# Low half of q by TensorE with minus the identity, copied out by ScalarE, in an attention and mixture-of-experts kernel

## The chip, the cores and the metric

One NeuronCore of a Trainium2 chip. The metric is the device time of one execution in microseconds; a comparison takes the median of several. The names used here: TensorE (PE in the profile; PEld is its weight load), VectorE (DVE), ScalarE (ACT), GpSimd (POOL), SyncE (SP, which here only issues DMAs).

## What is computed

The input is x of shape (32, 256, 128), float32. First differential attention with 16 heads of size 8, then a mixture of 8 experts of which each token takes 2, plus a shared expert; each with its residual and a layer norm. The part that the change touches is the first step of the attention:

```python
q1 = heads(q1_w, hs); q2 = heads(q2_w, hs)
k1 = heads(k1_w, hs); k2 = heads(k2_w, hs)
v = heads(v_w, 2 * hs)
att1 = jnp.einsum('bhqd,bhkd->bhqk', q1, k1) * scale
att2 = jnp.einsum('bhqd,bhkd->bhqk', q2, k2) * scale
att1 = softmax(where(causal, att1, -inf)); att2 = ...
att = att1 - lam * att2
y = jnp.einsum('bhqk,bhkd->bhqd', att, v)
```

## The kernel before, in words

The attention takes most of the time up to 874 us of the span, the experts the rest. The attention handles one batch element n of 256 tokens after another in `for i in range(B + 4)`, each iteration cut into 12 slots. The four compute engines and SyncE run the same double loop, each with its own list of what it does in slot s of iteration i. The order on an engine is thus written out by hand, and an engine takes its instructions strictly in that order; semaphores tie the engines together. An iteration is a software pipeline: while element i has its row maxima taken, element i-1 has its exponentials, i-2 its last sums, i-3 its output projection, i-4 its norm, and the projections for element i+1 and the transposed x of element i+2 are made.

Matrix products are made in reduced float32 (`float32r`) with operands split in two: a high half, the value rounded by a copy to that type, and a low half, the value minus the high one. A product is high x high + high x low + low x high (`product3`). So the projected q and k (128 x 512 each, in PSUM banks `y_bank` and `n_bank`) are turned into `part_hi[j]` and `part_lo[j]` (j = 0 for q, 1 for k), and SyncE spreads these with DMAs into the stacks `q_stack` and `k_stack` from which the scores are computed in iteration i+1:

- TensorE: `project(i+1, 0)` (q) at the end of slot 4, `project(i+1, 1)` (k) at the end of slot 5, each 6 matmuls of 256 columns (L918 to L920).
- ScalarE: `high_part` (L597, the copy at L601), q in slot 4, k in slot 5, behind that slot's exponential (L640). Around them: `square_den` (L629) and `normalize` (L655) in slot 4, `copy_x1` (L662) in slot 5, `save_x1` (L667) and `high_x` (L595) in slot 6.
- VectorE: `low_part` (L787, the subtraction at L789), q ahead of the maxima of slot 5, k ahead of those of slot 6; both read the same bank as the high copy and wait for it. Then the maxima (L805), the variance of y (L828) and `low_x` (L785) in slots 6 and 7. In every fourth iteration (i = 8, 12, ... 28) VectorE also runs the `choose` steps of the routing in some slots, in the next one (i = 9, 13, ... 29) `place_records` and `name_slots` in slots 4 and 5.
- SyncE: `spread_high(q)`, `spread_low(q)`, `spread_high(k)`, `spread_low(k)` in this order (L408 to L422), in slot 5.

`scores(n, s)` (L959) computes the scores for the maxima of element n and for the exponentials of element n-1; it waits for the first maximum of the slot before and for the exponential of the slot before. In slot 7 TensorE runs, behind `scores`, `gate` (L1100), `shift` (transposes of the maxima, L1021) and `transpose_heads` (L1070), which waits for `low_x` because it writes the bank that `low_x` reads; ScalarE copies its result out (L635) ahead of the exponential of slot 8.

Other users of the bank `y_bank`: `attend` (slots 8 to 2) and `turn_x1` (L1092, slot 6) wait for the low half of q to be read out of it.

Of the kernel before, what the change touches and what calls it, by code (L numbers as in the profile page):

```python
# [10 lines left out]
P = 128  # L11
# [223 lines left out]
def attention(nc, sb, sem, banks, ident, bias, route, t):  # L235
# [17 lines left out]
    ident_bf = sb("ident_bf", [P, P], BF16)  # L253
    causal = sb("causal", [P, P], BF16)
# [74 lines left out]
    part_done = sem("part_done")  # L329
# [49 lines left out]
    def wait(eng, s, value):  # L379
        if value > 0:  # L380
            eng.wait_ge(s, value)
# [11 lines left out]
    with blk as block:  # L393

        @block.sync
        def _(sp):
# [20 lines left out]
            def spread_low(n, j):  # L417

                sp.wait_ge(part_done, 2 * n + j + 1)
                wait(sp, exp_ready, 2 * SLOTS * (n - 3))  # L420
                stack, r = (q_stack, k_stack)[j][n % 4], (1, 2)[j]
                sp.dma_start(stack[r:P:4].bitcast(F32), part_lo[j][:].bitcast(F32)).then_inc(stack_in[j][n % 4], 16)  # L422
# [54 lines left out]
        def _(pool):  # L477
# [11 lines left out]
            nc.gpsimd.tensor_copy(ident_bf[:], ident[:]).then_inc(consts_ready, 1)  # L489
            route.set_up_pool(pool)  # L490
# [92 lines left out]
        def _(act):  # L583
# [18 lines left out]

            def save_v(n):
                act.wait_ge(v_ready, n + 1)
                wait(act, y_ready, QUADS * (n - 3))
                nc.scalar.activation(v_aug[n % 4][:, :, :, 0:DV],
                                     n_bank.rearrange("p (t h d) -> p t h d", t=NQT, d=DV),
                                     ACT.Copy).then_inc(v_saved, 1)
# [65 lines left out]
            high_part(0, 1)  # L674
            high_x(1)
            for i in range(2, 4):
                fill_stack(i)
            for i in range(B + 4):
                for s in range(SLOTS):
# [22 lines left out]
                    if s == 5 and live(i + 1):  # L702
                        high_part(i + 1, 1)
                    if s == 4 and live(i - 4):
                        normalize(i - 4)
# [22 lines left out]
        def _(dve):  # L728
# [58 lines left out]
            def low_part(n, j):  # L787
                dve.wait_ge(part_hi_done, 2 * n + j + 1)
                nc.vector.tensor_sub(part_lo[j][:], (y_bank, n_bank)[j], part_hi[j][:]).then_inc(part_done, 1)  # L789
# [71 lines left out]
            low_part(0, 0)  # L861
            low_part(0, 1)
            low_x(1)
            for i in range(B + 4):
                for s in range(SLOTS):
                    if s == 5 and live(i + 1):
                        low_part(i + 1, 0)
                    if s == 6 and live(i + 1):
                        low_part(i + 1, 1)
# [43 lines left out]
        def _(pe):  # L913
# [18 lines left out]
            def project(n, j):  # L932

                if j == 0:
                    pe.wait_ge(xT_saved, n + 1)
                    if n == 0:
                        pe.wait_ge(w_ready, 1)
                    wait(pe, y_saved, QUADS * (n - 2))
                else:
                    pe.wait_ge(v_saved, n + 1)  # L940
                dst = (y_bank, n_bank)[j]
                for m in range(2):
                    last = product3(dst[:, m * T:(m + 1) * T], w_hi[:, 2 * j + m, :], w_lo[:, 2 * j + m, :],
                                    xT_hi[:], xT_lo[:], m == 0)
                last.then_inc(part_ready, 1)

            def values(n):
# [3 lines left out]
                if n == 1:  # L951
                    pe.wait_ge(part_done, 2 * n)
# [58 lines left out]
            def shift(n, o):  # L1011

                pe.wait_ge(max_done, 2 * (SLOTS * n + 6 * (o + 1)))
                if o == 0:
                    wait(pe, part_done, 2 * upto(n + 1))
# [9 lines left out]
            def attend(n, g):  # L1025
# [3 lines left out]
                if g == 0:  # L1029
# [4 lines left out]
                    wait(pe, part_done, 2 * upto(n + 2) - 1)  # L1034
# [51 lines left out]
            def turn_x1(n):  # L1086
                pe.wait_ge(x1_done, n + 1)
                wait(pe, part_done, 2 * upto(n + 5) - 1)
# [21 lines left out]
            pe.wait_ge(consts_ready, 1)  # L1110
# [3 lines left out]
            project(0, 1)  # L1114
            turn_x(1)
            for i in range(B + 4):
                for s in range(SLOTS):
# [16 lines left out]
                    if s == 5 and live(i + 1):  # L1134
                        project(i + 1, 1)
                    if s == 4 and route_at(i) is not None:
# [559 lines left out]
```

## Time and profile before

| | |
|---|---|
| median of 3 runs | 1415.35 us (1414.19 to 1417.13) |
| the profiled execution | 1407.9 us, of which span 1406.2 us |
| TensorE matmul busy | 1219.7 us, 87% of the span |
| VectorE busy | 1066.5 us, 76% |
| ScalarE busy | 950.0 us, 68% |
| GpSimd busy | 899.9 us, 64% |
| mean granted TensorE clock | 0.946 of full speed |
| VectorE, maxima (L805) | 768 of 683 ns, 492.9 us |
| ScalarE, exponentials (L640) | 384 of 1022 ns, 392.5 us |

The table is read as follows: a busy share is an average over the attention and the experts. TensorE's busy time includes time in which matmuls wait in the array for one another. What matters for one edit is not the share but the place: the timeline of one iteration shows which engine's operation was the last to arrive at each wait.

### The profile page before, as it was taken

The page shows a single profiled execution, that of the slowest core. Times are in us where ns is not written, and L with a number is a line of the kernel's source. Part 1 is how long each engine was busy: PE and PEld are TensorE (multiplying, and loading weights), DVE is VectorE, ACT ScalarE, POOL GpSimd, SP SyncE. Part 2 cuts the span into 40 slices and gives each one's busy share as a digit, 9 for nine tenths or more (in the row PEclk, how much of TensorE's full clock was granted, in tenths as well). Part 3 has the DMA queues.
Part 4 walks back from the last instruction along what each step waited for, and adds up shares of the span by engine and source line. Part 5 has one row for each costly group of instructions (what it writes and reads, how often), then busy time and mean ns, then how long its engine had stood idle before and what let it go on. Part 6 is the DMA issues. An engine that isn't in the chain of part 4 may idle for free. (4 is left out here: it accounts for less than half of the span.)

```text
span 1406.2 us, 31205 instructions
## 1 busy us (share of the span) xinstructions
PE 1219.7 (87%) x10601; PEld 815.4 (58%) x10601; DVE 1066.5 (76%) x2409; ACT 950.0 (68%) x1484; POOL 899.9 (64%) x1446
## 2 busy tenths in 40 slices
PE   5889999899899989999898998843799999999874
PEld 3455556555555555555565555532577777777652
DVE  4677888878977988978988888423776667667897
ACT  1366777667766776767767667523588877888776
POOL 0256676688679678778778768763325555555576
PEclk9999999899999999999999999766899999999988
DMA  4312322332333224133223312013636666663453
GB/s 153 104 51 85 126 93 74 109 122 76 111 116 109 76 100 144 63 112 128 98 85 117 105 63 74 17 34 104 228 109 227 232 233 226 221 226 121 140 163 103
DMA packets 112229, 171.49 MB, mean 122 GB/s; under 512 B 13157, under 2 KB 61207, under 8 KB 106954
## 3 DMA queue, kind: packets, MB, share of 16 engines
q1 hardware_dynamic: 100554, 149.42, 31.1%
q0 software_dynamic: 9088, 16.94, 3.6%
q10 hardware_dynamic: 2432, 3.15, 0.6%
q8 instruction: 87, 1.43, 0.4%
q14 instruction: 68, 0.56, 0.1%
HBM read 78.83 MB, written 38.97 MB: 84 GB/s over the span
## 5 line engine op out<-in xcount | busy, mean ns | idle before, releaser
L805 DVE TENSOR_REDUCE maxima<-pair 128x2 f32<-128x512 f32 (+1 forms) x768 | 492.9, 683 | 127.7 <-PE pair L1008 126.6
L640 ACT ACTIVATE probs<-pair 128x1024 f32<-128x1024 f32 x384 | 392.5, 1022 | 109.3 <-PE pair L997 106.7
L505 POOL TENSOR_SCALAR_AFFINE_SELECT probs<-probs 128x512 f32<-128x512 f32 (+1 forms) x384 | 300.7, 791 | 190.4 <-ACT probs L640 188.2
L989 PE MATMUL pair<-k_stack,q_stack 31*128 31x256 f32 (+1 forms) x2048 | 223.4, 314 | 76.5 <-DVE maxima L805 48.6
L989 PEld LDWEIGHTS pair<-k_stack,q_stack 31*128 31x128 f32 x2048 | 153.3, 192 | 182.3 <-DVE maxima L805 130.1
L1404 POOL DMA_INDIRECT y_dram<-y_row,xin x156 | 153.7, 985 | 153.3 <-DVE y_row L1550 109.3
L1585 DVE TENSOR_TENSOR h_lo<-h,h_hi 128x512 fp32r<-128x512 f32 x220 | 164.3, 750 | 86.1 <-ACT h_hi L1467 86.0
L997 PE MATMUL pair<-q_stack,k_stack 32*128 32x128 f32 (+1 forms) x2048 | 222.9, 316 | 3.7 <-ACT probs L640 3.6
L1048 PE MATMUL pair<-probs,v_aug 128*32 128x512 f32 (+1 forms) x2048 | 205.7, 522 | 0.0
L1008 PE MATMUL pair<-causal,ident_bf 128*128 128x256 bf16 (+1 forms) x768 | 185.8, 325 | 0.0
L624 ACT ACTIVATE y_sb<-pair 128x512 f32<-128x512 f32 x128 | 76.5, 598 | 121.6 <-PE pair L1048 120.9
L130 POOL DMA_INDIRECT xs_dram<-rec,slot_i x128 | 129.2, 1009 | 41.9 <-issue 28.6
L997 PEld LDWEIGHTS pair<-q_stack,k_stack 32*128 32x128 f32 x2048 | 150.9, 193 | 7.8 <-ACT probs L640 4.5
L1467 ACT ACTIVATE h_hi<-h 128x512 fp32r<-128x512 f32 x220 | 139.0, 632 | 7.0
L1048 PEld LDWEIGHTS pair<-probs,v_aug 128*32 128x32 f32 x2048 | 55.5, 113 | 120.7 <-issue 111.7
L1464 ACT ACTIVATE h<-pair,bias_block 128x512 f32<-128x512 f32 x156 | 106.1, 680 | 0.1
L1438 ACT ACTIVATE x_hi<-pair 128x512 fp32r<-128x512 f32 x55 | 32.9, 599 | 85.0 <-PE pair L1623 85.0
L1059 PE MATMUL pair<-ident,y_sb 128*128 128x128 f32 x512 | 80.3, 280 | 2.1 <-ACT y_sb L624 2.0
L1614 PE MATMUL pair<-h_hi,w_block 128*128 128x512 f32 x156 | 65.7, 421 | 4.6
L1059 PEld LDWEIGHTS pair<-ident,y_sb 128*128 128x128 f32 x512 | 56.5, 141 | 21.5 <-ACT y_sb L624 10.5
L1614 PE MATMUL pair<-x_hi,w_block 128*128 128x512 f32 x156 | 68.4, 438 | 0.0
L1008 PEld LDWEIGHTS pair<-causal,ident_bf 128*128 128x128 bf16 x768 | 44.1, 98 | 37.7 <-issue 2.9
(205 smaller groups left out, 2388.8 us busy)
## 6 DMA issues: line engine op xcount, KB each, us to landing
w_block<-w_dram SPq DMA_DIRECT2D x39, 1024.0 KB, 5.0
q_stack<-part_hi SPq DMA_DIRECT2D x64, 256.0 KB, 2.7
k_stack<-part_hi SPq DMA_DIRECT2D x64, 256.0 KB, 3.0
xin<-xs_dram SPq DMA_DIRECT2D x39, 260.0 KB, 4.7
q_stack<-part_lo SPq DMA_DIRECT2D x32, 256.0 KB, 3.4
k_stack<-part_lo SPq DMA_DIRECT2D x32, 256.0 KB, 3.6
w_block<-y_dram SPq DMA_DIRECT2D x16, 512.0 KB, 4.2
w_dram<-fw_hi SPq DMA_DIRECT2D x9, 512.0 KB, 3.2
```

Source lines behind the costliest of these rows:

```text
L505: nc.gpsimd.affine_select(out=v, in_=v, compare_op=ALU.is_ge, fill=0.0, base=0, pattern=[[0, v.shape[1]], [1, P]], channel_multiplier=-1). ...
L640: nc.scalar.activation(probs[s // 6][:, s % 6].rearrange("p b q -> p (b q)"), exp_pair[:].rearrange("p b q -> p (b q)"), ACT.Exp, scale=SC ...
L805: nc.vector.reduce_max(dst, src, AX.X).then_inc(max_done, 1)
L989: mm(max_bank[(c + b) % 3][:, a * w:(a + 1) * w], q[r, g, at:at + P], k[r, g, m * T:m * T + w], start=(a == 0), stop=False, skip_group_che ...
L997: last = mm(exp_pair[:, b, a * w:(a + 1) * w], k[r, g, at:at + P], q[r, g, at:(m + 1) * T], start=(a == 0), stop=(a == (3 if both else 1)) ...
L1008: mm(dst, ident_bf[:], causal[:].unsqueeze(1).broadcast_to([P, dst.shape[1], P]), start=False, stop=True, skip_group_check=True).then_inc( ...
L1048: last = mm(dst, v_aug[n % 4][:, kt, 4 * g + u, :], rhs, start=(kt == 0), stop=(kt == 1))
L1059: last = nc.tensor.transpose(m_bank[:, k * P:(k + 1) * P], y_sb[g % 2][:, k * P:(k + 1) * P], ident[:])
L1404: nc.gpsimd.indirect_dma_start(y_dram[:], bass.IndirectOffsetOnAxis(ap=x[:, k, C:C + 1].bitcast(I32), axis=0), y_row[b % 2][:, k, :], None ...
L1467: nc.scalar.activation(h_hi[c % 4][:], h[c % 4][:], ACT.Copy).then_inc(hi_done, 1)
L1585: nc.vector.tensor_sub(h_lo[c % 4][:], h[c % 4][:], h_hi[c % 4][:]).then_inc(lo_done, 1)
L1614: mm(dst, a_lo, b_hi, start=first, stop=False)
```

## The change

The low half of q is no longer a subtraction on VectorE. TensorE adds minus the high half to the bank that holds q, by one matmul of 512 columns with minus the identity as weights (`take_high`, in slot 5 behind the k projection), so that the bank then holds the low half. ScalarE copies it out (`low_q`, in slot 5 behind the high half of k). k keeps its subtraction on VectorE (`low_k`). The semaphore `part_done`, which counted both low halves, becomes `q_part_done` and `k_part_done`, and each wait takes the one that it needs; `part_left` tells ScalarE that the matmul is done. Minus the identity is made once by GpSimd, and TensorE's first work waits for it.

```diff
+    minus_ident = sb("minus_ident", [P, P], F32R)
...
-    part_done = sem("part_done")
+    part_left = sem("part_left")
+    q_part_done = sem("q_part_done")
+    k_part_done = sem("k_part_done")
...
-                sp.wait_ge(part_done, 2 * n + j + 1)
+                sp.wait_ge((q_part_done, k_part_done)[j], n + 1)
...
+            nc.gpsimd.tensor_scalar(minus_ident[:], ident[:], -1.0, None, ALU.mult).then_inc(consts_ready, 1)
...
+            def low_q(n):
+                act.wait_ge(part_left, n + 1)
+                nc.scalar.activation(part_lo[0][:], y_bank, ACT.Copy).then_inc(q_part_done, 1)
+
...
             high_part(0, 1)
+            low_q(0)
             high_x(1)
...
                     if s == 5 and live(i + 1):
                         high_part(i + 1, 1)
+                        low_q(i + 1)
...
-            def low_part(n, j):
-                dve.wait_ge(part_hi_done, 2 * n + j + 1)
-                nc.vector.tensor_sub(part_lo[j][:], (y_bank, n_bank)[j], part_hi[j][:]).then_inc(part_done, 1)
+            def low_k(n):
+                dve.wait_ge(part_hi_done, 2 * n + 2)
+                nc.vector.tensor_sub(part_lo[1][:], n_bank, part_hi[1][:]).then_inc(k_part_done, 1)
...
-            low_part(0, 0)
-            low_part(0, 1)
+            low_k(0)
             low_x(1)
             for i in range(B + 4):
                 for s in range(SLOTS):
-                    if s == 5 and live(i + 1):
-                        low_part(i + 1, 0)
                     if s == 6 and live(i + 1):
-                        low_part(i + 1, 1)
+                        low_k(i + 1)
...
+            def take_high(n):
+
+                pe.wait_ge(part_hi_done, 2 * n + 1)
+                mm(y_bank, minus_ident[:], part_hi[0][:], start=False, stop=True, skip_group_check=True
+                   ).then_inc(part_left, 1)
+
...
-                    wait(pe, part_done, 2 * upto(n + 1))
+                    wait(pe, k_part_done, upto(n + 1))
...
-                    wait(pe, part_done, 2 * upto(n + 2) - 1)
+                    wait(pe, q_part_done, upto(n + 2))
...
-                wait(pe, part_done, 2 * upto(n + 5) - 1)
+                wait(pe, q_part_done, upto(n + 5))
...
-            pe.wait_ge(consts_ready, 1)
+            pe.wait_ge(consts_ready, 2)
             turn_x(0)
             project(0, 0)
             values(0)
             project(0, 1)
+            take_high(0)
             turn_x(1)
...
                     if s == 5 and live(i + 1):
                         project(i + 1, 1)
+                        take_high(i + 1)
```

## Rows read from the trace of the kernel before

**Rows 1.** The page, costliest groups: line, engine, out<-in, count | busy us, mean ns | idle.
```profile
L1614 PE MATMUL pair<-h_hi,w_block 128*128 128x512 f32 x156 | 65.7, 421 | 4.6
```

**Rows 2.** Waits, 27 to 874 us: who waited for whom, us, times, longest.
```profile
PE pair L1070 <- DVE xT_lo L785: 9.7, 24, 1.4
```

**Rows 3.** Windows of iterations 19, 17, 21: us, busy by engine, PEclk, DMA, GB/s.
```profile
545.04:571.24 26.20, 24.09 (x277) 15.28 (x275) 22.65 (x55) 18.85 (x30) 22.73 (x42) 1.00 0.34 111
490.15:518.47 28.32, 25.83 (x286) 16.14 (x284) 22.94 (x57) 19.88 (x32) 21.41 (x38) 0.94 0.24 84
597.88:627.29 29.41, 27.21 (x286) 17.25 (x284) 22.95 (x57) 18.96 (x30) 22.68 (x42) 0.88 0.34 117
```

**Rows 4.** Timeline, ScalarE, plain iteration 19: start us, us, instruction [idle before].
```profile
546.38 0.60 ACT L601 ACTIVATE part_hi<-pair 128x512 fp32r<-128x512 f32 x1 [0.33 <-PE pair L920]
...
547.79 1.01 ACT L640 ACTIVATE probs<-pair 128x1024 f32<-128x1024 f32 x1
...
548.70 0.59 ACT L601 ACTIVATE part_hi<-pair 128x512 fp32r<-128x512 f32 x1
...
549.18 0.42 ACT L662 ACTIVATE rec<-rec 128x256 f32<-128x256 f32 x1
...
549.52 1.02 ACT L640 ACTIVATE probs<-pair 128x1024 f32<-128x1024 f32 x1
...
550.71 0.39 ACT L595 ACTIVATE xT_hi<-pair 128x256 fp32r<-128x256 f32 x1
```

**Rows 5.** Timeline, VectorE, the same stretch.
```profile
549.32 0.69 DVE L789 TENSOR_TENSOR part_lo<-pair,part_hi 128x512 fp32r<-128x512 f32 x1 [0.42 <-ACT part_hi L601]
...
551.12 0.68 DVE L828 TENSOR_REDUCE y_var<-y_sq 128x32 f32<-128x512 f32 x1
...
551.72 0.42 DVE L785 TENSOR_TENSOR xT_lo<-pair,xT_hi 128x256 fp32r<-128x256 f32 x1
```

**Rows 6.** Timeline, TensorE matmuls, the same stretch.
```profile
548.95 0.35 PE L989 MATMUL pair<-k_stack,q_stack 31*128 31x256 f32 x1 [0.77 <-DVE maxima L805]
...
549.61 0.38 PE L929 MATMUL pair<-ident,x_in 128*128 128x128 f32 x2
...
549.83 0.38 PE L1092 MATMUL pair<-ident,rec 128*128 128x128 f32 x2
...
550.69 0.35 PE L989 MATMUL pair<-k_stack,q_stack 31*128 31x256 f32 x1 [0.48 <-DVE maxima L805]
...
551.73 0.38 PE L1021 MATMUL pair<-ident,maxima 128*16 128x128 f32 x2
...
552.39 0.63 PE L1070 MATMUL pair<-ident,y_out 128*128 128x128 f32 x4 [0.28 <-DVE xT_lo L785]
```

**Rows 7.** Timeline, choosing iteration 20, three engines.
```profile
574.90 0.59 ACT L601 ACTIVATE part_hi<-pair 128x512 fp32r<-128x512 f32 x1
...
575.48 0.38 PE L989 MATMUL pair<-k_stack,q_stack 31*128 31x256 f32 x1 [1.11 <-DVE maxima L805]
...
575.94 0.68 DVE L789 TENSOR_TENSOR part_lo<-pair,part_hi 128x512 fp32r<-128x512 f32 x1
...
576.07 1.02 ACT L640 ACTIVATE probs<-pair 128x1024 f32<-128x1024 f32 x1 [0.28 <-PE pair L997]
...
577.27 0.38 PE L989 MATMUL pair<-k_stack,q_stack 31*128 31x256 f32 x1 [0.52 <-DVE maxima L805]
...
579.00 0.63 PE L1070 MATMUL pair<-ident,y_out 128*128 128x128 f32 x4 [0.31 <-DVE xT_lo L785]
```

**Rows 8.** Timeline, naming iteration 21, ScalarE and TensorE.
```profile
602.35 1.02 ACT L640 ACTIVATE probs<-pair 128x1024 f32<-128x1024 f32 x1
...
604.27 0.53 PE L989 MATMUL pair<-k_stack,q_stack 31*128 31x256 f32 x1 [1.23 <-DVE maxima L805]
```

**Rows 9.** Timeline, the start, SyncE's DMA issues and TensorE.
```profile
11.38 0.62 SPq L422 DMA_DIRECT2D q_stack<-part_lo  x1
...
20.14 0.80 PE L989 MATMUL pair<-k_stack,q_stack 31*128 31x256 f32 x4 [6.13 <-DMA k_stack<-part_lo]
```

More of the change, by code:

```diff
@@ L938, in project @@
                     wait(pe, y_saved, QUADS * (n - 2))
+                    if n == 1:
+                        pe.wait_ge(q_part_done, n)
                 else:
@@ L951, in values @@
                 if n == 1:
-                    pe.wait_ge(part_done, 2 * n)
+                    pe.wait_ge(k_part_done, n)
                 wait(pe, shift_saved, 2 * (n - 1))
```

## The prediction, made before the changed kernel was run

> **What bounds the kernel now.** I read the page first, for the engines' shares and what a large matmul lasts [rows 1], then the waits of the attention stage, then the lengths of whole iterations, and last the timeline of three iterations, engine by engine. In the loop `for i in range(B + 4)` no single engine is the bound. TensorE, ScalarE and VectorE hand each other one slot at a time: the scores of slot s wait for the exponential and for the first maximum of slot s-1. So a part that is added or removed counts only where its engine's chain arrives last. The change touches slots 5 to 7. The wait that closes them is TensorE at L1070 (heads) for `xT_lo`: it is named 24 times in the stage [rows 2].
>
> Three kinds of iteration have to be kept apart, because VectorE carries different routing work in slots 4 and 5. *Plain* ones: 19 of the 31 in which a q part is made. *Choosing* ones (i = 8, 12, ... 28), with the choose steps ahead of the low part: 6. *Naming* ones (i = 9, 13, ... 29), with the slots' places and names: 6. A plain one lasts 26.20 us [rows 3]. All times below are of i = 19, 20 and 21, one of each kind.
>
> **A plain iteration, ScalarE** [rows 4]. From the high half of q (546.38) to the exponential of slot 6 (549.52, ends 550.54) ScalarE never rests. The high half of k starts at 548.70 and the next operation at 549.18, so a 128x512 copy takes 0.48 us of a full queue, although it lasts 0.60. **VectorE** [rows 5] by contrast rests in this stretch, 0.42 us before the low half of k, which starts at 549.32, 0.03 after the high half of k has ended (548.70 + 0.59 = 549.29). **TensorE** [rows 6] rests 0.77 us before the scores of slot 6 and 0.48 us before those of slot 7. The rows name the maxima for both. The first is really ScalarE: the exponential of slot 5 ends at 547.79 + 1.01 = 548.80 [rows 4] and the scores follow at 548.95 [rows 6]; so is the second, 550.54 to 550.69. An exponential's end therefore reaches TensorE after 0.15 us.
>
> **The change, part by part.**
> 1. *Removed: the subtraction of q's low half on VectorE*, 32 x 0.69 us [rows 5]. In a plain iteration this gives nothing: the next fixed point on VectorE is the low half of k, which waits for ScalarE [rows 5], and ScalarE's work ahead of that is unchanged.
> 2. *Added: one 128x512 matmul* behind the k projection. The trace of before has none in this place. Its bounds are 0, where it fills idle time, and the 0.42 us that a whole 128x512 matmul lasts [rows 1]. I take 0: what hides it is the 0.77 us (1.11 in a choosing iteration) for which TensorE rests right behind it [rows 6, 7]. Without that cover it would cost up to 0.42. Its own wait, for the high half of q, was met at 546.38 + 0.60 = 546.98 [rows 4], over a microsecond before. Behind it are queued the scores of slot 6.
> 3. *Added: the copy of the low half on ScalarE*, behind the high half of k: 0.48 us of a queue that is full. It pushes `copy_x1`, the exponential of slot 6 (549.52 to about 550.01), `save_x1` and the high half of x (550.71 + 0.49 = 551.20, ends 551.59) [rows 4]. Who waits for them? The scores of slot 7 move from 550.69 to about 551.18. The low half of x on VectorE starts at 551.72, not because of ScalarE but because y's variance runs until 551.80 [rows 5]; 551.59 + 0.03 is still ahead of it by 0.10. So L1070 stays at 552.39 as far as VectorE goes. On TensorE the scores, the gate and the transposes of the maxima stand before L1070. The last of these start at 551.73, and two such transposes take 0.22 us of the queue (549.61 to 549.83), so the work takes 551.73 + 0.22 - 550.69 = 1.26 us [rows 6]; moved, it ends at 551.18 + 1.26 = 552.44, 0.05 behind 552.39. Bounds: 0, and the full 0.49 if the margin of 0.10 at `xT_lo` fails. I take 0.05. Cost: 19 x 0.05 = +1.0 us.
> 4. *Moved: the wait of the q stack's low DMA* from VectorE's subtraction to ScalarE's copy. On SyncE the two k spreads of high half and the low one of k are queued behind it. The stack is wanted only by the next iteration's first scores, half an iteration later: 0 in the loop. The reuse of the bank by `turn_x1` (L1092) now waits for the copy: it would end at 549.18 + 0.60 = 549.78 [rows 4], and L1092 starts at 549.83 [rows 6]: 0, inside the 0.05 above.
> 5. *The start.* There the first scores do wait for the last k DMA, 6.13 us [rows 9]. Before, q's low DMA had been issued ahead of k's high half; now the low copy (0.48 us, or the whole 0.60) and that DMA's issue (0.62 us [rows 9]) stand between it and the k spreads: 1.1 to 1.2 us, and 0 if the DMAs share their way. I take +1.1. Minus the identity on GpSimd is made long before the weights are there: 0.
> 6. *Choosing iterations* [rows 7]. Here VectorE is late: its second low part starts at 575.94 although the high half of k ended at 574.90 + 0.59 = 575.49. With the first one gone it starts at 575.52, 0.42 earlier, and with it the variance, the low half of x and L1070 (579.00). ScalarE: in a full queue the exponential of slot 6 starts 0.82 us behind the high half of k (548.70 to 549.52 [rows 4]); with the new copy 1.31, so 574.90 + 1.31 = 576.21 in place of 576.07, before which it rested. The slot-7 scores follow at 576.21 + 1.02 + 0.15 = 577.38 (577.27 before), and TensorE's own work reaches L1070 at 577.38 + 1.26 = 578.64, behind VectorE's 579.00 - 0.42 = 578.58. Gain 0.36 each, 6 x 0.36 = -2.2 us.
> 7. *Naming iterations* [rows 8]. TensorE rests 1.23 us before the slot-7 scores, for VectorE. VectorE would be up to 0.6 us earlier; but the slot-6 exponential moves from 602.35 to 602.84, ends 603.86, and TensorE can follow at 604.01 instead of 604.27. ScalarE takes over as the bound, and 0.26 is left: 6 x 0.26 = -1.6 us.
>
> Sum without the clock: 1.0 + 1.1 - 2.2 - 1.6 = -1.7 us.
>
> **The clock.** The naming iterations have a price beside their wait. i = 17 lasts 28.32 us at a mean granted clock of 0.94, i = 21 29.41 us at 0.88, against 26.20 at 1.00 [rows 3]. In i = 21 the scores right behind the 1.23 us wait last 0.53 us instead of the 0.35 of a plain iteration [rows 6, 8]: the clock has gone to 1.2 GHz. All six naming iterations have such a fall (they last 28.3 to 29.4 us). Of the excess about 0.75 us is VectorE's delay itself (1.23 against 0.48), so a fall costs 28.32 - 26.20 - 0.75 = 1.4 us, a double one 2.5, and the six (i = 21 and 25 double) 4 x 1.4 + 2 x 2.5 = 10.6 us. The change shortens the wait ahead of them (1.23 to 0.97) and puts a matmul into the one before. That speaks for fewer falls. Against it, the wait before slot 7 of the plain iterations doubles (0.48 to 0.97). I count one fall less on balance: -1.9 us.
>
> Forecast: -1.7 - 1.9 = -3.6 us. The profiled execution took 1407.9 us, 0.5% under the median of 1415.35; the sum is made on the former and carried over unchanged: 1411.7 us.
>
> **The rivals.**
> *A. The falls of the naming iterations all go.* For: the shorter wait, the added work. Against: 0.97 us is still a long rest, and 0.26 is a small part of it. -1.7 - 10.6 = -12.3, 1403.0 us. The Trainium skill, "TensorE: Matmul & The Clock Gate", section "What's actually happening", says that throttled is the default and activity releases it; by that, added matmuls could pay for themselves. The trace agrees only in that the falls follow long rests.
> *B. Slower, by new falls.* Plain iterations now rest 0.97 us before slot 7. For: as long as what will precede the falls in a naming one. Against: the sum of both rests there grows little (0.77 + 0.48 to about 0.55 + 0.97). Price 1.4 each; from the fourth on (4 x 1.4 = 5.6 against 1.7 and the 0.2% of 2.8) it decides. With seven: -1.7 + 9.8 = +8.1, 1423.5 us. The same page, section "A second HAM failure mode: psum-queue depth-cycling", warns that short rests between groups of matmuls suffice to make the clock swing. The trace bears that out for 1.23 us and not for 0.77.
> *C. Slower, as ScalarE is the bound.* The 0.10 us margin at `xT_lo` fails, and the 0.49 lands in each plain iteration: 19 x (0.49 - 0.05) = +8.4, less 1.7: +6.7, 1422.0 us. It decides from a loss of 0.25 us per iteration.
> *D. Neither clock nor margins move*: -1.7, 1413.7 us. This is also where it ends if the offloaded subtraction was hidden in the other iterations too (then about +2).
>
> **How the numbers follow.** Forecast 0.40 (its own range 1408 to 1415), A 0.16, B 0.14, C 0.12, D 0.18. A comparison of this kernel can tell about 0.2%, 2.8 us. Faster: 0.25 of the forecast's 0.40, all of A, 0.03 of D: 0.44. Slower: 0.02 of the forecast, B and C but for 0.04, and 0.02 of D: 0.26. Same: 0.30. The range reaches into A and into B and C: 1402 to 1421.
>
> **What would show it.** L1070 in plain iterations at the same distance from the slot-5 exponential as before (4.60 us) with its wait for `xT_lo` shrunk to nearly nothing; the rest before the slot-7 scores about 0.97 us, released by the exponential; choosing iterations shorter by 0.36, naming ones by 0.26 at full clock; the first scores 1.1 us later. Wrong would be: DVE `xT_lo` waiting for ACT `xT_hi` (C), or half-clock stretches in plain iterations (B).

## The result, and the profile after

The changed kernel takes **1400.3 us** (median) against 1412.6 us for the kernel before, run beside it: ratio **0.992, 95% interval 0.989 to 0.995**. The forecast was 1411.7 us with a range from 1402 to 1421: faster was right, the size was not. One run of 1549 us was disturbed and is left out of the ratio. Two later comparisons gave 0.994 (0.992 to 0.997) and 0.995 (0.993 to 0.997), so the first lies at the strong end. The profiled execution took 1400.4 us (before: 1407.9), its mean granted clock was 0.949 (before: 0.946).

The page after, span and engines' shares (busy time in us, share of the span, instructions):

```profile
span 1398.4 us, 31271 instructions
...
PE 1222.8 (87%) x10633; PEld 819.5 (59%) x10633; DVE 1046.5 (75%) x2377; ACT 963.4 (69%) x1516; POOL 900.6 (64%) x1447
```

VectorE gave up 1066.5 - 1046.5 = 20.0 us of busy time, ScalarE took on 963.4 - 950.0 = 13.4 us and TensorE 3.1 us. None of these three differences is the gain; what counts is which engine arrives last at the waits. The waits of TensorE from 27 to 874 us (who waited for whom: us, times, longest), the kernel before first, then the changed one:

```profile
PE pair L989 <- DVE maxima L805: 47.4, 72, 1.2
PE pair L989 <- ACT probs L640: 17.2, 41, 1.4
```

```profile
PE pair L1004 <- ACT probs L648: 49.2, 84, 1.4
PE pair L1004 <- DVE maxima L815: 11.1, 25, 1.1
PE pair L1085 <- DVE xT_lo L795: 1.3, 2, 0.9
```

L1004 is the L989 of before, L1085 its L1070. The wait for `xT_lo` had 9.7 us in 24 instances [rows 2] and has 1.3 us in 2. But the scores now wait for ScalarE's exponentials, 49.2 us instead of 17.2, and for VectorE's maxima only 11.1 instead of 47.4. The work moved from one engine that was late to another that is now late, except where VectorE was far behind.

**A plain iteration (i = 19)**, ScalarE, which answers to [rows 4]: start us, us, instruction [idle before].

```profile
546.51 0.59 ACT L605 ACTIVATE part_hi<-pair 128x512 fp32r<-128x512 f32 x1
546.99 0.60 ACT L609 ACTIVATE part_lo<-pair 128x512 fp32r<-128x512 f32 x1
547.47 0.43 ACT L670 ACTIVATE rec<-rec 128x256 f32<-128x256 f32 x1
547.77 1.03 ACT L648 ACTIVATE probs<-pair 128x1024 f32<-128x1024 f32 x1
...
549.53 1.02 ACT L648 ACTIVATE probs<-pair 128x1024 f32<-128x1024 f32 x1 [0.18 <-PE pair L1012]
```

The new copy (L609) starts 0.48 us behind the high half of k and `copy_x1` 0.48 us behind it: the price of a 128x512 copy in a full queue, as read off before. VectorE and TensorE of the same stretch, which answer to [rows 5] and [rows 6]:

```profile
547.13 0.69 DVE L799 TENSOR_TENSOR part_lo<-pair,part_hi 128x512 fp32r<-128x512 f32 x1 [0.73 <-ACT part_hi L605]
...
549.53 0.41 DVE L795 TENSOR_TENSOR xT_lo<-pair,xT_hi 128x256 fp32r<-128x256 f32 x1
```

```profile
545.84 0.40 PE L959 MATMUL pair<-part_hi,minus_ident 128*128 128x512 f32 x1
546.76 0.35 PE L1004 MATMUL pair<-k_stack,q_stack 31*128 31x256 f32 x1 [0.52 <-ACT probs L648]
...
548.95 0.35 PE L1004 MATMUL pair<-k_stack,q_stack 31*128 31x256 f32 x1 [0.86 <-ACT probs L648]
...
549.99 0.38 PE L1036 MATMUL pair<-ident,maxima 128*16 128x128 f32 x2
550.20 0.63 PE L1085 MATMUL pair<-ident,y_out 128*128 128x128 f32 x4
```

The added matmul (L959) lasts 0.40 us and TensorE still rests 0.52 us behind it. The rest before the slot-7 scores grew from 0.48 us [rows 6] to 0.86. The heads (L1085) no longer wait for `xT_lo`. From the slot-5 exponential (ACT L648, 545.61) to them it is 550.20 - 545.61 = 4.59 us, against 4.60 before: to this point a plain iteration at full clock costs nothing more.

**Whole iterations**, windows of i = 19 (plain), 16 (choosing), 21 (naming) and 26 (plain, with a fall), from one slot-4 exponential to the next: us, then busy us and instruction count of PE, PEld, DVE, ACT and POOL, granted clock, DMA share, GB/s.

```profile
542.85:569.15 26.30, 24.27 (x277) 15.39 (x275) 22.14 (x54) 19.39 (x30) 21.78 (x39) 1.00 0.34 110
459.05:485.29 26.24, 24.29 (x278) 15.38 (x276) 24.40 (x64) 19.36 (x31) 16.55 (x34) 1.00 0.29 97
598.39:624.63 26.24, 24.64 (x287) 15.72 (x285) 21.99 (x56) 19.28 (x31) 21.14 (x38) 1.00 0.38 131
730.03:759.15 29.12, 27.32 (x278) 16.95 (x276) 21.08 (x50) 20.42 (x32) 24.36 (x42) 0.88 0.25 84
```

This is where the time went. The plain window is 0.10 us longer than before (26.30 against 26.20 [rows 3]; from slot 0 to slot 0 iteration 19 takes 26.03 and 26.05), the choosing one shorter (26.24; 26.64 before). Naming iteration 21 lasted 29.41 us at a clock of 0.88 [rows 3] and lasts 26.24 at 1.00. None of the six naming iterations has a fall any more. In return plain iteration 26 has one, 29.12 us at 0.88; in the profile of before no plain iteration from 4 to 30 has any. By kind, from here on from one slot-0 exponential to the next: the six naming iterations went from 172.2 to 157.6 us (-14.5), the twelve plain ones of i = 4 to 30 from 312.1 to 315.5 (+3.4, nearly all of it i = 26), the six choosing ones from 164.3 to 165.1 (one fall before, two after), the start up to the first exponential from 50.0 to 51.5. The span as a whole is 7.8 us shorter.

### The profile page after: what moved, and what is told of

Its sections match the earlier page's. It is cut to its first block and busy times, and to the rows that moved or that the text cites. A ratio compares the mean times of both kernels' runs of the same rounds, so it can differ in the third digit from the quotient of the medians.

```text
span 1398.4 us, 31271 instructions
## 1 busy us (share of the span) xinstructions
PE 1222.8 (87%) x10633; PEld 819.5 (59%) x10633; DVE 1046.5 (75%) x2377; ACT 963.4 (69%) x1516; POOL 900.6 (64%) x1447
## 5 line engine op out<-in xcount | busy, mean ns | idle before, releaser
L648 ACT ACTIVATE probs<-pair 128x1024 f32<-128x1024 f32 x384 | 392.6, 1022 | 101.8 <-PE pair L1012 97.1
L1004 PE MATMUL pair<-k_stack,q_stack 31*128 31x256 f32 (+1 forms) x2048 | 223.7, 314 | 73.3 <-ACT probs L648 49.2
L1004 PEld LDWEIGHTS pair<-k_stack,q_stack 31*128 31x128 f32 x2048 | 154.4, 193 | 181.4 <-DVE maxima L815 125.4
L1063 PE MATMUL pair<-probs,v_aug 128*32 128x512 f32 (+1 forms) x2048 | 201.7, 513 | 0.0
```

The costliest lines, as they stand in the source:

```text
L648: nc.scalar.activation(probs[s // 6][:, s % 6].rearrange("p b q -> p (b q)"), exp_pair[:].rearrange("p b q -> p (b q)"), ACT.Exp, scale=SC ...
L1004: mm(max_bank[(c + b) % 3][:, a * w:(a + 1) * w], q[r, g, at:at + P], k[r, g, m * T:m * T + w], start=(a == 0), stop=False, skip_group_che ...
L1063: last = mm(dst, v_aug[n % 4][:, kt, 4 * g + u, :], rhs, start=(kt == 0), stop=(kt == 1))
```

## The experiments

A **fall** is counted wherever an iteration from 4 to 30 contains a stretch of granted clock at 1.2 GHz instead of 2.4. The groups are plain (i = 4 to 7, 10, 11, 14, 19, 22, 23, 26, 30; 12), naming (6), choosing (6) and i = 15, 18, 27 (3). All ratios are against the kernel before on the same chip. The falls are those of one profiled execution each; other executions of the same kernel have others. The last column is the mean of the naming iterations without a fall.

| run | median us | ratio (95%) | falls plain / naming / choosing / 15, 18, 27 | full-clock naming iteration |
|---|---|---|---|---|
| before | 1407.7 to 1412.6 | 1 | 0 / 6 / 1 / 2 | none |
| changed, first | 1400.3 | 0.992 (0.989 to 0.995) | 1 / 0 / 2 / 1 | 26.27 |
| after_again | 1402.3 | 0.994 (0.992 to 0.997) | 2 / 0 / 0 / 1 | 26.25 |
| after_third | 1401.7 | 0.995 (0.993 to 0.997) | 2 / 1 / 1 / 2 | 26.25 |
| vector_relief_only | 1395.8 | 0.991 (0.987 to 0.994) | 1 / 0 / 0 / 2 | 26.23 |
| matmul_only | 1406.8 | 0.998 (0.995 to 1.000) | 0 / 3 / 0 / 2 | 26.78 |
| scalar_copy_only | 1417.5 | 1.008 (1.005 to 1.010) | 6 / 3 / 1 / 0 | 26.79 |
| vector_load_back | 1443.2 | 1.023 (1.018 to 1.029) | not used | not used |
| vector_load_back_bank | 1413.9 | 1.004 (1.002 to 1.006) | 2 / 3 / 1 / 1 | 26.79 |
| before_filled | 1400.1 | 0.995 (0.992 to 0.997) | 1 / 2 / 0 / 3 | 26.80 |
| after_filled | 1390.6 | 0.989 (0.986 to 0.991) | 1 / 0 / 0 / 1 | 26.27 |
| copy_x1_later | 1396.0 | 0.991 (0.988 to 0.995) | 0 / 2 / 0 / 2 | 26.24 |
| copy_x1_later_filled | 1390.0 | 0.988 (0.984 to 0.991) | 0 / 0 / 0 / 1 | 26.22 |
| vector_relief_filled | 1391.6 | 0.989 (0.985 to 0.992) | 1 / 0 / 0 / 2 | 26.22 |

The theory: the gain is VectorE's relief in the naming iterations, which takes the falls of the clock there, and ScalarE's copy gives a part of it back by new falls in plain iterations. The rivals: the added matmul keeps the clock up; the difference is chance of the clock; ScalarE's copy costs by its own time.

**after_again**: the changed kernel once more, no edit.

> The changed kernel once more, beside the kernel before on one chip, as the measure for the others. Ratio expected 0.990 to 0.995 (it was 0.992). If the clock's falls sit in other iterations than in its first profile (there: i = 2, 3, 8, 18, 20, 26 of the attention) while the six naming iterations (i = 9, 13, ... 29) stay free of them, that is for the theory that VectorE's delay made the falls there; if falls are back in two or more naming iterations, their absence in the first profile was chance.

0.994, with no fall in a naming iteration and two in plain ones. The gain is there again, and a third smaller. Its profiled execution took 1395.3 us and its median is 1402.3; the mean granted clock of its twelve executions runs from 0.931 to 0.949. So the clock differs between executions of one kernel.

**vector_relief_only**: the kernel before, with the subtraction of q's low half cut to 8 of 512 columns. The other columns are set to zero once, so the kernel leaves out most of q's low half and its output is less exact.

```diff
-                nc.vector.tensor_sub(part_lo[j][:], (y_bank, n_bank)[j], part_hi[j][:]).then_inc(part_done, 1)
+                c = (8, 2 * T)[j]
+                nc.vector.tensor_sub(part_lo[j][:, 0:c], (y_bank, n_bank)[j][:, 0:c], part_hi[j][:, 0:c]
+                                     ).then_inc(part_done, 1)
```

> The kernel before, but VectorE subtracts only 8 of q's 512 columns (the low half of q is left out but for these, so the output is less exact); no matmul, no copy on ScalarE. Theory V (VectorE's subtraction made TensorE wait in choosing and naming iterations, and the clock fell behind that wait): all of the gain or more, about 1398 us where before is 1411 (ratio 0.990), naming iterations free of falls, 26.2 us each or less. Rival M (the added matmul keeps the clock up): only the waits go, about 1408 (ratio 0.998), and the naming iterations keep their falls (28.3 us).

0.991: more than the whole change gives in its two repeats (6.6 us below after_again on the same chip), and about what it gave in the first comparison. The window of naming iteration 17, 28.32 us at 0.94 before [rows 3], and TensorE in its slots 6 and 7:

```profile
475.64:501.87 26.23, 24.32 (x285) 15.58 (x283) 23.01 (x63) 19.89 (x30) 16.32 (x34) 1.00 0.23 81
```

```profile
487.99 0.35 PE L992 MATMUL pair<-k_stack,q_stack 31*128 31x256 f32 x1 [0.53 <-DVE maxima L808]
...
489.91 0.38 PE L992 MATMUL pair<-k_stack,q_stack 31*128 31x256 f32 x1 [0.65 <-DVE maxima L808]
```

With neither matmul nor copy the falls of the naming iterations are gone, and the wait for VectorE before the slot-7 scores is 0.65 us instead of 1.23 [rows 8]. So VectorE's relief alone suffices for the gain, and no naming iteration falls with it in this profile nor in that of vector_relief_filled below.

**matmul_only**: the kernel before, with matmuls of 512 columns in all (zero weights) in the k projection. GpSimd makes the zero weights once.

```diff
+                    if j == 1 and m == 1:
+                        for h in range(2):
+                            mm(dst[:, 0:T], no_weights[:], xT_hi[:], start=False, stop=True, skip_group_check=True)
```

> The kernel before with 512 columns of matmul with zero weights added inside the k projection, nothing else moved: TensorE's part of the change alone. Theory V: the wait behind it shrinks by 0.2 us, the wait before the slot-7 scores of the naming iterations stays 1.2 us and they keep their falls; ratio 0.998 to 1.002. Rival M: the falls go, ratio about 0.993.

0.998, with an interval that reaches 1: the matmul costs nothing, and at most helps a little. Three of six naming iterations still fall. TensorE in slots 6 and 7 of one of them (i = 17):

```profile
492.21 0.35 PE L994 MATMUL pair<-k_stack,q_stack 31*128 31x256 f32 x1 [0.32 <-DVE maxima L807]
...
494.69 0.38 PE L994 MATMUL pair<-k_stack,q_stack 31*128 31x256 f32 x1 [1.20 <-DVE maxima L807]
```

The matmul fills the first rest (0.32 us) and leaves the second, for VectorE's maxima, at 1.20. It alone does not take the falls away; whether the three fewer than before are its doing, one profile of each kernel can't tell.

**scalar_copy_only**: the kernel before, with an idle copy of 128x512 at the place of `low_q`. It reads SBUF, not PSUM, and takes 0.52 us of ScalarE's queue instead of 0.48.

```diff
                         high_part(i + 1, 1)
+                        act.wait_ge(part_hi_done, 2 * (i + 1) + 1)
+                        nc.scalar.activation(part_spare[:], part_hi[0][:], ACT.Copy)
```

> The kernel before with one more 128x512 copy on ScalarE behind the high half of k (result unused), VectorE and TensorE as before: ScalarE's term of the change alone. Theory V with the margins as forecast: plain iterations 0.05 to 0.1 us longer, choosing and naming ones unchanged, ratio 1.000 to 1.003 if the falls stay as they are. Rival C (ScalarE is the bound): 0.4 us in each iteration, 12 us or more, ratio 1.009.

1.008: slower, by 9.8 us, where 1.000 to 1.003 had been expected. That is nearly the 1.009 named for the rival of ScalarE as the bound, but not by its mechanism. The copy's own time isn't it: plain iterations without a fall last 26.04 us, as before. But six of the twelve have one, five of them in slots 6 and 7 (behind rests of 0.96 us, at i = 30 of 1.17) and one, i = 10, in slot 0. TensorE in slots 6 and 7 of plain iteration 26, then the windows of i = 26 and 19:

```profile
743.89 0.35 PE L992 MATMUL pair<-k_stack,q_stack 31*128 31x256 f32 x1 [0.76 <-DVE maxima L808]
...
746.12 0.55 PE L992 MATMUL pair<-k_stack,q_stack 31*128 31x256 f32 x1 [0.96 <-ACT probs L641]
```

```profile
731.56:760.65 29.09, 26.95 (x276) 17.02 (x274) 21.69 (x51) 20.47 (x31) 22.49 (x39) 0.88 0.24 84
537.37:563.41 26.04, 23.90 (x276) 15.31 (x274) 21.60 (x51) 19.32 (x30) 22.73 (x40) 1.00 0.35 116
```

The scores behind the 0.96 us rest, which the exponential releases, last 0.55 us: the clock has gone, and the iteration takes 29.09 us instead of 26.04. That is rival B's mechanism, alone. The whole change has the same copy and only one or two such falls in a plain iteration. Two things differ: in the change the first rest is 0.52 us (the matmul stands in it) against 0.76 here, and VectorE is relieved. vector_load_back_bank below bears on it: it has the matmul, and VectorE is loaded as before, and two of its plain iterations fall, not six. That speaks for the matmul in the first rest, but from one profile each.

**vector_load_back**: the changed kernel with an idle subtraction of the same size put back on VectorE, from two tiles in SBUF.

```diff
+                    if s == 5 and live(i + 1):
+                        dve.wait_ge(w_ready, 1)
+                        dve.wait_ge(part_hi_done, 2 * (i + 1) + 1)
+                        nc.vector.tensor_sub(idle_out[:], w_hi[:], w_lo[:])
```

> The changed kernel with a subtraction of 512 columns (of other data, result unused) back on VectorE in the old place, with the old wait for the high half of q: matmul and ScalarE's copy stay, only VectorE's relief is undone. Theory V: the naming iterations are as late as before plus what ScalarE adds, their falls are back, ratio 1.000 to 1.005. Rival M: the matmul is still there, no falls, ratio about 0.995.

1.023, slower than any forecast. The load was not the one intended. The group of this subtraction (duration ns min/median/max), and VectorE and GpSimd around its longest instance:

```profile
L879 DVE TENSOR_TENSOR idle_out<-w_hi,w_lo x31: 691/1248/4499, 34.8 to 875.1; 128x512 f32<-128x512 f32 x31
```

```profile
533.21 4.50 DVE L879 TENSOR_TENSOR idle_out<-w_hi,w_lo 128x512 f32<-128x512 f32 x1 [0.32 <-ACT part_hi L606]
```

```profile
533.23 1.12 POOL L510 TENSOR_SCALAR_AFFINE_SELECT probs<-probs 128x1024 f32<-128x1024 f32 x1
534.30 1.27 POOL L500 TENSOR_TENSOR fw_lo<-fw_lo,fw_hi 128x512 fp32r<-128x512 f32 x1
535.52 0.63 POOL L510 TENSOR_SCALAR_AFFINE_SELECT probs<-probs 128x512 f32<-128x512 f32 x1
536.12 1.03 POOL L518 TENSOR_TENSOR y_sq<-y_one 128x512 f32<-128x512 f32 x1
537.12 1.08 POOL L510 TENSOR_SCALAR_AFFINE_SELECT probs<-probs 128x512 f32<-128x512 f32 x1
```

In the subtraction of the kernel one operand is in PSUM, and it lasts 0.68 or 0.69 us in the rows shown. This one begins with a row of GpSimd instructions and ends only when the fourth has ended (536.12 + 1.03 = 537.15, the subtraction at 537.71), though it started 0.02 us before the first of them. The fifth, the same masking as the third, lasts 1.08 us instead of 0.63 while the subtraction ends. So the run says nothing on the load and much on VectorE beside GpSimd; the next one has operands like those of the kernel.

**vector_load_back_bank**: the same with one operand in PSUM.

```diff
+                    if s == 5 and live(i + 1):
+                        dve.wait_ge(part_hi_done, 2 * (i + 1) + 1)
+                        nc.vector.tensor_sub(idle_out[:], max_bank[(2 * (SLOTS * i + 5) - 1) % 3],
+                                             w_hi[:].rearrange("p a c -> p (a c)"))
```

> Again VectorE's relief undone in the changed kernel, but now the idle subtraction reads one operand from a PSUM bank, as the old one did, since the one of the last call read two operands from SBUF and took up to 4.5 us beside GpSimd. Theory V: 0.69 us each; choosing iterations 26.8 and naming ones 26.8 us at full clock instead of 26.25 and 26.23, the multiplication `spot` again 0.66 us for 0.22, falls back in at least two of the six naming iterations; time at or above that of before, ratio 1.000 to 1.008. Rival M (the matmul did it): ratio 0.993 to 0.997.

```profile
L878 DVE TENSOR_TENSOR idle_out<-pair,w_hi x31: 681/692/692, 33.8 to 851.9; 128x512 fp32r<-128x512 f32 x31
```

TensorE's rest before the slot-7 scores of naming iteration 25, and the window of that iteration:

```profile
717.37 0.38 PE L1009 MATMUL pair<-k_stack,q_stack 31*128 31x256 f32 x1 [1.14 <-DVE maxima L816]
```

```profile
702.58:731.97 29.39, 27.54 (x286) 17.23 (x284) 23.92 (x63) 19.41 (x30) 18.77 (x38) 0.88 0.28 92
```

Every instance lasts 0.68 to 0.69 us, and the kernel is slower than before, 1.004. The falls of the naming iterations are back in three of six, though matmul and copy are those of the changed kernel. Naming iterations at full clock last 26.79 us again. Taken away, the subtraction took the falls along; put back, it brought half of them back.

**before_filled and after_filled**: two more matmuls of 512 columns each, whose result nobody reads, ahead of the transposes of x in slot 6, in the kernel before and in the changed one.

```diff
+                if n >= 2:
+                    for h in range(2):
+                        mm(m_bank, w_hi[:, 0, :], w_hi[:].rearrange("p a c -> p (a c)"), start=True, stop=True,
+                           skip_group_check=True)
```

> The kernel before with two matmuls of 512 columns more in slot 6, ahead of the transposes of x, whose results the transposes overwrite: they fill 0.4 us of the rest ahead of the slot-7 scores. If activity in that stretch is what keeps the clock, the falls go: lengths 26.0 (plain), 26.8 (choosing), 26.8 (naming), and of the iterations of before some 15 to 20 us, ratio 0.987 to 0.990. If the falls are set by the length of one rest alone (1.2 us goes to 0.8), the same. If neither, ratio 1.000.

> The changed kernel with the same two extra matmuls. With few falls in either, its distance from before_filled is the change's worth at full clock: 6 x 0.55 (choosing) + 6 x 0.55 (naming) - 1.5 (start) - 0.5 (plain) = 4.6 us, ratio 0.982 to 0.986. If the gain of the change was all clock, the two are equal.

0.995 and 0.989: both less than expected (0.987 to 0.990, and 0.982 to 0.986). Work for nothing makes both kernels faster, the one before by 7.6 us. TensorE before the slot-7 scores of naming iteration 17 of before_filled:

```profile
492.72 0.38 PE L993 MATMUL pair<-k_stack,q_stack 31*128 31x256 f32 x1 [0.76 <-DVE maxima L805]
```

The fill cuts this rest from 1.23 to 0.76 us, and two of six naming iterations fall instead of six. (matmul_only and scalar_copy_only, where the rest stays at 1.2 us, have three, so the count alone is weak; the 7.6 us are not.) Iteration 30 gets no fill, as there is no element 32 to transpose, and the one plain fall of after_filled and that of vector_relief_filled are both there; that of before_filled (i = 10) begins in slot 5, ahead of the fill. So no filled plain iteration falls in slots 6 and 7. As only 4 of 33 of them do in the three profiles of the changed kernel, this is a hint and no more. The change is worth 1400.1 - 1390.6 = 9.5 us on top of the fill, where 4.6 had been worked out without falls. In the profiles the naming iterations give 6.4 us of it (two falls, and six times 26.80 - 26.27 = 0.53 us) and the choosing ones 3.2, while the start takes 2.3 back. Here a page bears on it: the Trainium skill, "TensorE: Matmul & The Clock Gate", section "What's actually happening", has throttled as the default and activity as what releases it. By that idle matmuls can pay; the two filled kernels agree.

**copy_x1_later**: the changed kernel with `copy_x1` moved from slot 5 to slot 9, so that ScalarE's queue in slots 5 and 6 is as long as before.

```diff
-                    if s == 5 and live(i - 4):
+                    if s == 9 and live(i - 4):
                         copy_x1(i - 4)
```

> The changed kernel with ScalarE's copy_x1 (0.42 us) moved from slot 5 to slot 9, where ScalarE rests: the exponential of slot 6 starts 0.34 us earlier and TensorE's rest ahead of the slot-7 scores in plain iterations goes from 0.85 to 0.98 us back to about 0.6. Theory R (ScalarE's copy lengthens that rest, and the clock falls in plain iterations follow): at most one fall in the plain iterations without weight splitting, 3 us less than the changed kernel, ratio 0.988 to 0.992. Rival P (falls in plain iterations come by chance of alignment): ratio as the changed kernel's, 0.993 to 0.995.

0.991, and 5.8 us under the changed kernel on the same chip (after_third), though the two intervals of the ratios just overlap. TensorE in slots 6 and 7 of plain iteration 19, and the windows of naming iteration 13 and of that plain one:

```profile
546.38 0.35 PE L1004 MATMUL pair<-k_stack,q_stack 31*128 31x256 f32 x1 [0.52 <-ACT probs L648]
...
548.26 0.35 PE L1004 MATMUL pair<-k_stack,q_stack 31*128 31x256 f32 x1 [0.55 <-ACT probs L648]
```

```profile
367.49:395.27 27.78, 26.17 (x286) 15.87 (x284) 22.96 (x62) 19.28 (x29) 17.83 (x36) 0.94 0.30 98
534.02:560.20 26.18, 24.40 (x277) 15.39 (x275) 20.98 (x50) 19.28 (x29) 20.92 (x37) 1.00 0.34 113
```

The second rest is 0.55 us instead of 0.86, and no plain iteration falls. But two naming ones do (i = 13: 27.78 us at 0.94), though their rests in slots 6 and 7 are short too (0.29 and 0.59 us). So the length of the rest is not the whole rule.

**copy_x1_later_filled**: both edits together.

> The same with the two extra matmuls in slot 6. Theory R: the fewest falls, 1386 to 1390 us where before is 1408, ratio 0.984 to 0.988. Rival P: as after_filled, 0.989.

0.988, the lowest: no fall but one among i = 15, 18 and 27. It takes 17.9 us less than the kernel before and 11.8 us less than the changed one (after_third) on the same chip. But its interval overlaps that of after_filled (0.989), so that `copy_x1`'s place adds anything on top of the fill isn't shown.

**vector_relief_filled**: the relief of VectorE with the fill, without matmul and copy.

> The kernel of vector_relief_only (q's low half left out but for 8 columns) with the two extra matmuls: what the relief of VectorE is worth when neither ScalarE's copy nor a fall takes from it. From before_filled (0.9945) at full clock 6 x 0.55 + 6 x 0.55 = 6.6 us: 0.990 if falls stay as in before_filled, 0.984 if those of the naming iterations go.

0.989, as after_filled. 0.984 had been expected if the naming falls went, and they went. With the rests filled, matmul and copy together cost nothing that can be measured, which is within about 0.4%. That fits with the copy costing through the clock and not by its own time.

**after_third**: the changed kernel once more, beside the last four.

> The changed kernel a third time, as the measure for the three others on this chip: 0.992 to 0.995, naming iterations free of falls, one to three falls among the plain ones.

0.995, one fall in a naming iteration, two in plain ones.

**Taken together.** Without VectorE's relief (the kernel before, matmul_only, scalar_copy_only, vector_load_back_bank, before_filled) 17 of 30 naming iterations fall; with it (the eight others in the table, vector_load_back left out, whose load was another and which has four of six) 3 of 48. The medians rest on more executions than the profiles, and agree: apart from vector_load_back, the ratios without the relief are 0.998 to 1.008 and with it 0.991 to 0.995; with the fill they are 0.995 and 0.988 to 0.989. Part by part: relief -0.95%, matmul -0.23%, copy +0.76%, sum -0.42%; measured -0.5 to -0.8%. Each part is uncertain by 0.25 to 0.3%, so the sum agrees but is no proof. The mean granted clock over whole executions, the experts included, points the same way (mean of all executions of a comparison): 0.935 for scalar_copy_only against 0.945 for the kernel before, 0.946 for vector_relief_only against 0.940, and for the whole change 0.941 against 0.940 and 0.942 against 0.939. So in the whole change the falls that go and those that come largely cancel.

## Why the prediction was wrong

1. *Removed subtraction, plain iterations, nothing*: right. VectorE now rests 0.73 us before the low half of k (547.13) instead of 0.42 [rows 5].
2. *Added matmul, 0*: right as to its own time. 0.52 us of rest remain behind it, and matmul_only is not slower.
3. *Copy of 0.48 us, +0.05 in each plain iteration*: right. 0.48 was measured twice over; the slot-7 scores moved by 0.45 us against the slot-4 exponential, the heads by 0 in i = 19, and full-clock plain iterations last 26.07 us instead of 26.04, those of i = 4 to 7 25.99 instead of 25.90. Two differ: i = 30 went from 25.56 to 25.99, so there nearly the whole copy counts, and i = 10, behind a naming iteration, from 26.65 to 26.11. The rest before the slot-7 scores was forecast at 0.97 and is 0.86.
4. *Wait moved on SyncE and on `turn_x1`, 0*: right. No such wait is named among TensorE's.
5. *Start, +1.1*: a little small. The first exponential came 51.5 us into the span instead of 50.0, +1.5 (+1.0 and +1.3 in the two repeats). The wait of the first scores is 7.41 us instead of 6.13 [rows 9]; here are SyncE's issues and these scores. The low half's DMA, issued at 11.38 us before [rows 9], now goes at 14.55, right ahead of k's two. So it no longer goes early, while TensorE and ScalarE are still at k.

```profile
14.55 0.53 SPq L425 DMA_DIRECT2D q_stack<-part_lo  x1
15.12 1.39 SPq L417 DMA_DIRECT2D k_stack<-part_hi  x2
16.56 1.28 SPq L425 DMA_DIRECT2D k_stack<-part_lo  x1
```

```profile
21.66 0.80 PE L1004 MATMUL pair<-k_stack,q_stack 31*128 31x256 f32 x4 [7.41 <-DMA k_stack<-part_lo]
```

6. *Choosing iterations, -0.36 each*: right, slightly small. i = 16 went from 26.78 to 26.25 us; the mean of 16, 20 and 28 without falls is 26.25 to 26.42 against 26.79, so -0.37 to -0.54.
7. *Naming iterations, -0.26 each*: mechanism right, size off. ScalarE did take over as the last to arrive. But a full-clock naming iteration lasts 26.25 us (26.27 in the first profile), where those of the kernels without the relief last 26.78 to 26.80 (the kernel before has none at full clock): -0.54. The low half of x on VectorE came not 0.26 but 0.57 us earlier against the slot-4 exponential, and 0.44 of it come from an instruction that the change doesn't touch, the second multiplication of `spot` in `name_slots`. VectorE and GpSimd of naming iteration 21, before and then after:

```profile
601.71 0.78 DVE L201 TENSOR_TENSOR spot<-picked,place 128x64 f32<-128x64 f32 x2
```

```profile
601.70 0.72 POOL L505 TENSOR_SCALAR_AFFINE_SELECT probs<-probs 128x512 f32<-128x512 f32 x1 [0.31 <-ACT probs L640]
```

```profile
602.10 0.35 DVE L201 TENSOR_TENSOR spot<-picked,place 128x64 f32<-128x64 f32 x2
```

```profile
602.23 0.71 POOL L509 TENSOR_SCALAR_AFFINE_SELECT probs<-probs 128x512 f32<-128x512 f32 x1 [0.32 <-ACT probs L648]
```

Before, the two multiplications last 0.78 us together and end with GpSimd's masking beside them (601.70 + 0.72 = 602.42). After, the second starts at the same 602.23 as the masking and isn't held: 0.35 us together. It is so in all six naming iterations of either kernel, and in vector_load_back_bank the pair is back at 0.78 to 0.79. The relief moved these two on VectorE out from under GpSimd's masking, and the scores of slot 7 follow the exponential:

```profile
604.49 0.35 PE L1004 MATMUL pair<-k_stack,q_stack 31*128 31x256 f32 x1 [0.85 <-ACT probs L648]
```

8. **The clock, "one fall less on balance", -1.9: this is the step that failed.** All six naming iterations lost their fall, which I had priced at 10.6 us (measured: 14.5 less 6 x 0.54 for waiting time, 11.3) and set aside as rival A with a chance of 0.16. I had argued that 0.26 of a 1.23 us rest is too little to matter. The rest became 0.85 and the one before it shrank from 0.54 to 0.29, and vector_relief_only shows the naming falls gone with a rest of 0.65 and no other part of the change. The opposite term, new falls in plain iterations, was a rival with a chance of its own (B), and is real: one or two of twelve in the change, six of twelve in scalar_copy_only. Its price was mis-sized as well: 1.4 us for a new fall, where the plain iterations with one last 29.1 us in place of 26.03, so 3.1. I had put both terms into one small net number; they are two large ones, each from a part of its own. Net of the waiting (-3.8, point 9), what is left for the clock is -12.3 + 3.8 = -8.5 us in the comparison that was forecast, but only -3.0 and -2.3 in the two repeats. So the net of -1.9 was not far off in the repeats, by luck: it held neither of the two terms. The number of A, 1403.0, lies nearest to 1400.3, and this is in part luck too, as A had no new falls in plain iterations.
9. *Rival C*, ScalarE as the bound in plain iterations: did not happen; the 0.10 us margin at `xT_lo` held in i = 19. What costs 0.43 us at i = 30 was not traced. *Rival D*: without any change of the clock the terms are 6 x -0.54 (naming) + 6 x -0.43 (choosing) + 4 x 0.09 (i = 4 to 7) + 0.4 (i = 1 to 3, 80.7 to 81.1, with falls in both kernels) + 1.3 (start) = -3.8 us instead of -1.7. What the change gave beyond that I put down to the clock, as point 8 has it.
10. *The range*: its lower end, 1402, was case A less 1 us. With A's falls and the terms as they are, 1415.35 - 3.8 - 10.6 = 1401.0 would have been the end, less any margin. Besides, the base was high: the same kernel before took 1412.6 us over six runs, not 1415.35; with that base the end is 1398.2, and 1400.3 lies within.

What stays open: why a naming iteration with short rests falls now and then (i = 13 and 29 in copy_x1_later), what sets whether a plain iteration with a 0.86 us rest falls (two falls in 12 in each of the repeats, with the others equal to 0.1 us), and how much of the spread between 0.992 and 0.995 is the clock's chance. The falls at i = 15, 18 and 27, of which every kernel but scalar_copy_only has at least one, begin in slots 6 and 7 too in most cases; what makes them was not tried.

## What to carry to other kernels

When TensorE rests about a microsecond in every round of a loop, and the granted clock of some rounds is under 1.00, cost an edit by what it does to each of these rests, part by part, and put down the falls that go and those that come as two terms with chances of their own; here the falls of the naming iterations were three times the whole term of waiting time. Move work from a late engine to another only where the other has idle time in that very stretch: here the relief alone was worth 0.9% and the copy alone cost 0.8%, and matmuls that compute nothing, put into the rest, gave another 0.2% to 0.6% (the 0.2%, on top of the relief alone, is within the noise). And before trusting a duration on VectorE, look at what GpSimd runs beside it when both operands are in SBUF.

## What the runs showed of the hardware

- **VectorE beside GpSimd.** A 128x512 subtraction with both operands in SBUF lasted 0.69 us at least, 1.25 in the median and 4.50 at most, while with one operand in PSUM all 31 instances lasted 0.68 to 0.69. The 4.50 us span four GpSimd instructions without a gap. The Trainium skill, "SBUF — State Buffer", section "SBUF: two separate sides", says that the port pair shared by the two engines is an exclusive lock, taken by an operation with two SBUF inputs on VectorE against one on GpSimd that reads SBUF, and that the loser blocks fully. These rows agree, and so does `spot` (0.78 against 0.35 us for two small multiplications).
- **Filler matmuls paid.** 1024 columns per iteration that compute nothing made the kernel before 0.55% faster (0.9945, interval 0.992 to 0.997).
- **A large copy is cheaper in a full queue than its duration.** Behind each other, 128x512 copies from PSUM on ScalarE last 0.60 us and take 0.48.
- **The granted clock fell to 1.2 GHz after rests of under a microsecond** (0.96 us in scalar_copy_only) in iterations that otherwise equal those that kept it (0.86 and 0.85 in i = 19 and i = 26 of the changed kernel, with a fall only in the second).
